# First attention of a two-layer transformer kernel: score steps of two key tiles, and a ScalarE loop over single heads

## What was changed

In the first attention a step now holds two key tiles (B = 2): 16 steps a head, with 4 chunks and two turns each, and four V products a step (two for each key tile) between the third and the fourth chunk, in the order that the second attention already had. AHEAD is 12 for both attentions (it was 8 in the first), and SHIFT stays 3, now in the larger steps. For both attentions ScalarE's loop body holds one head, where it held two, and the copy of the output goes to one buffer per unit. For the second attention (B = 1) the order of TensorE's work is the one of before.

```diff
--- before.py
+++ after.py
@@ -85,8 +85,9 @@
         self.U = units
         self.G = NC4 // units
         self.W = P // self.G
-        self.STEPS = units * NT
-        self.CH = self.STEPS * self.G
+        self.B = units
+        self.STEPS = units * NT // self.B
+        self.CH = self.STEPS * self.B * self.G
         self.MPS = 32 // self.STEPS
 
         self.terms = [(0, 0), (0, 1), (1, 0)]
@@ -179,7 +180,8 @@
     H, HD, G, W, U, STEPS, CH = sh.H, sh.HD, sh.G, sh.W, sh.U, sh.STEPS, sh.CH
     MCH, SLOTS, SBANKS, SHIFT = 32, 8, 3, 3
     TURNS = MCH + 1 + U
-    AHEAD = 12 if sh.MPS == 2 else 8
+    AHEAD = 12
+    B, QS, UNIT_STEPS = sh.B, sh.B * sh.G, NT // sh.B
     LEAD = MCH + AHEAD + 1
     with ExitStack() as ctx:
         sc = Scope(nc, ctx, prefix)
@@ -200,7 +202,7 @@
         row_max = sc.sb("row_max", [P, NT])
         max_parts = sc.sb("max_parts", [P, 2, NT], FP16)
         max_rows = sc.sb("max_rows", [2 * NT, P], FP16)
-        o_sb = [sc.sb(f"o_sb{i}", [P, BANK]) for i in range(2)]
+        o_sb = [sc.sb(f"o_sb{i}", [P, BANK]) for i in range(U)]
         rsum = sc.sb("rsum", [P, G, 4])
         ps_m = sc.ps("ps_m", [P, 2, 2 * BANK])
         ps_s = sc.ps("ps_s", [P, SBANKS, BANK])
@@ -226,7 +228,7 @@
         own_step = sc.sem("own_step")
         norm_step = sc.sem("norm_step")
         block = ctx.enter_context(nc.Block())
-        FREE_STEPS = SLOTS // G
+        FREE_STEPS = SLOTS // QS
 
 
 
@@ -235,7 +237,7 @@
         def round_turns(with_next, with_second):
             out = []
             for r in range(STEPS):
-                if U == 2 and r == NT + 2 - SHIFT:
+                if U == 2 and r == UNIT_STEPS + 2 - SHIFT:
                     out.append((r, "x", 0))
                 if r == STEPS - 1:
                     out.append((r, "x", U - 1))
@@ -391,7 +393,7 @@
                 else:
 
                     pe.wait_ge(o_copied, h * U + what + 2)
-                    src = o_sb[what if U == 2 else par]
+                    src = o_sb[what]
                     for c in range(4):
                         last = pe.transpose(ps_m[:, slot, c * P:(c + 1) * P], src[:, c * P:(c + 1) * P], ident[:, :])
                     last.then_inc(m_done, 1)
@@ -408,16 +410,18 @@
 
             def probs_v(h, par, s):
 
-                kt = s % NT
-                pe.wait_ge(exp_done, h * CH + (SBANKS + G * (s + 1)))
-                if kt == 0:
-
-                    pe.wait_ge(o_copied, h * U + (s // NT + 1))
+                pe.wait_ge(exp_done, h * CH + (SBANKS + QS * (s + 1)))
+                if s % UNIT_STEPS == 0:
+
+                    pe.wait_ge(o_copied, h * U + (s // UNIT_STEPS + 1))
                 if s == 0:
                     pe.wait_ge(v_in, h + 1)
-                for g in range(G):
-                    last = pe.matmul(ps_o[g * W:(g + 1) * W, :], vh[par][:, kt, :], probs[:, (s * G + g) % SLOTS, :],
-                                     start=(kt == 0), stop=(kt == NT - 1))
+                for b in range(B):
+                    kt = s % UNIT_STEPS * B + b
+                    for g in range(G):
+                        last = pe.matmul(ps_o[g * W:(g + 1) * W, :], vh[par][:, kt, :],
+                                         probs[:, (s * QS + b * G + g) % SLOTS, :],
+                                         start=(kt == 0), stop=(kt == NT - 1))
                 last.then_inc(pv_done, 1)
 
             def step(h, par, s, between, before, loads_of, after_v=False):
@@ -428,27 +432,17 @@
                     pe.wait_ge(maxrow_in[par], loads_of * ROWS_LOAD)
 
                 between = list(between)
-                if sh.tiled:
-                    late = between[2:] if after_v else []
-                    early = between[:2] if after_v else between
-                    for g in range(G - 1):
-                        score_chunk(h, par, s * G + g)
-                        if g < len(early):
-                            early[g]()
-                    if before:
-                        probs_v(*before)
-                    score_chunk(h, par, s * G + G - 1)
-                    for turn_now in late:
-                        turn_now()
-                    return
-                for g in range(G):
-                    score_chunk(h, par, s * G + g)
-                    if between:
-                        between.pop(0)()
-                while between:
-                    between.pop(0)()
+                late = between[2:] if after_v else []
+                early = between[:2] if after_v else between
+                for q in range(QS - 1):
+                    score_chunk(h, par, s * QS + q)
+                    if q < len(early):
+                        early[q]()
                 if before:
                     probs_v(*before)
+                score_chunk(h, par, s * QS + QS - 1)
+                for turn_now in late:
+                    turn_now()
 
             pe.sem_inc(pv_done, FREE_STEPS)
             if sh.tiled:
@@ -496,30 +490,33 @@
             act.reg_load(scale, exp_scale[0:1, 0:1].bitcast(I32))
 
             def exps(h, s):
-                for q in range(s * G, (s + 1) * G):
+                for q in range(s * QS, (s + 1) * QS):
                     act.wait_ge(s_done, h * CH + (q + 1))
-                    if q == s * G:
+                    if q == s * QS:
 
                         act.wait_ge(pv_done, h * STEPS + (s + 1))
                     act.activation(probs[:, q % SLOTS, :], ps_s[:, q % SBANKS, :], ACT.Exp,
                                    scale=scale).then_inc(exp_done, 1)
 
-            def copy_out(h, par, unit):
-
-                act.wait_ge(pv_done, h * STEPS + (FREE_STEPS + (unit + 1) * NT))
-                act.copy(o_sb[unit if U == 2 else par][:, :], ps_o[:, :]).then_inc(o_copied, 1)
-
-            def one(h, par, kind, loads):
+            def copy_out(h, unit):
+
+                act.wait_ge(pv_done, h * STEPS + (FREE_STEPS + (unit + 1) * UNIT_STEPS))
+                act.copy(o_sb[unit][:, :], ps_o[:, :]).then_inc(o_copied, 1)
+
+            def one(h, kind):
                 for s in range(1, STEPS):
                     exps(h, s)
-                    if s == NT:
-                        copy_out(h, par, 0)
+                    if U == 2 and s == UNIT_STEPS:
+                        copy_out(h, 0)
                 if kind != "last":
                     exps(h + 1, 0)
-                copy_out(h, par, U - 1)
+                copy_out(h, U - 1)
 
             exps(0, 0)
-            run_rounds(act, one)
+            with act.Fori(0, H - 2) as i:
+                one(i, "loop")
+            one(H - 2, "second last")
+            one(H - 1, "last")
 
         @block.vector
         def _(dve):
```

## What the kernel has to compute

```python
q = (x @ Wq.T).reshape(b, t, N_HEADS, HEAD_DIM)
kv_latent = x @ Wkv_down.T
k = (kv_latent @ Wk_up.T).reshape(b, t, N_HEADS, HEAD_DIM)
v = (kv_latent @ Wv_up.T).reshape(b, t, N_HEADS, HEAD_DIM)
scores = jnp.einsum('bqhd,bkhd->bhqk', q, k) * scale
attn = jax.nn.softmax(scores, axis=-1)
out = jnp.einsum('bhqk,bkhd->bqhd', attn, v)
```

## The kernel as it stood

| what | value |
|---|---|
| median of 3 runs | 2301.63 us (2300.85 to 2302.19) |
| the profiled execution | 2301.09 us, span 2299.2 us |
| TensorE busy | 1780.1 us (77%) |
| VectorE busy | 1447.6 us (63%) |
| ScalarE busy | 1107.0 us (48%) |
| score products of the first attention (L406) | 192.3 us, x512, 388 ns each |
| V products of the first attention (L419) | 277.8 us, x1024, 621 ns each |
| max products of the first attention (L382) | 170.4 us, x512, 418 ns each |
| reductions of the first attention (L534) | 311.5 us, x256, 1224 ns each |
| exponentials of the first attention (L504) | 294.6 us, x512, 597 ns each |

### Its profile

One profiled execution on the slowest core, in us unless ns is written; L12 is line 12 of the kernel. 1 busy time (PEld: TensorE's weight loads), 2 busy tenths in 40 slices (PEclk: granted clock), 3 DMA queues, 4 the chain that ended last, 5 costly groups with the idle time before them and its releaser, 6 DMA issues. The chain is left out here.

```text
span 2299.2 us, 35505 instructions
## 1 busy us (share of the span) xinstructions
PE 1780.1 (77%) x10196; PEld 786.8 (34%) x10196; DVE 1447.6 (63%) x2554; ACT 1107.0 (48%) x2198; POOL 424.2 (18%) x488
## 2 busy tenths in 40 slices
PE   3977999999999587378613599999999998567730
PEld 3952222222222487248611022222222222335630
DVE  5446666666661444756345989999999994474422
ACT  1532355555566243114201078888888888412310
POOL 1231000000000022147464200000000000017736
PEclk9987799999999798598856599999999999788965
DMA  4123011100100111315632110110101010004642
GB/s 179 34 53 96 28 29 29 28 14 14 28 14 1 40 31 32 139 28 173 121 99 62 21 32 17 26 23 20 29 17 29 21 23 2 19 6 117 149 87 63
DMA packets 87563, 113.39 MB, mean 49 GB/s; under 512 B 16609, under 2 KB 67041, under 8 KB 86706
## 3 DMA queue, kind: packets, MB, share of 16 engines
q1 hardware_dynamic: 74674, 86.12, 12.7%
q0 software_dynamic: 12800, 26.24, 6.3%
HBM read 72.26 MB, written 27.46 MB: 43 GB/s over the span
## 5 line engine op out<-in xcount | busy, mean ns | idle before, releaser
L534 DVE TENSOR_REDUCE a2s_half_max<-a2s_ps_m 128x1 f32<-128x1024 f32 x512 | 597.0, 1218 | 33.5 <-PE a2s_ps_m L382 29.3
L504 ACT ACTIVATE a2s_probs<-a2s_ps_s 128x512 f32<-128x512 f32 x1024 | 534.7, 603 | 169.3 <-PE a2s_ps_s L406 168.3
L534 DVE TENSOR_REDUCE a1s_half_max<-a1s_ps_m 128x1 f32<-128x1024 f32 x256 | 311.5, 1224 | 166.1 <-PE a1s_ps_m L382 165.3
L504 ACT ACTIVATE a1s_probs<-a1s_ps_s 128x512 f32<-128x512 f32 x512 | 294.6, 597 | 249.3 <-PE a1s_ps_s L406 241.0
L406 PE MATMUL a2s_ps_s<-a2s_sq,a2s_sk 64*128 64x512 f16 x1024 | 298.3, 387 | 19.7 <-ACT a2s_probs L504 18.2
L419 PE MATMUL a1s_ps_o<-a1s_probs,a1s_vh 128*64 128x512 f32 x1024 | 277.8, 621 | 0.4 <-ACT a1s_o_sb L510 0.2
L419 PE MATMUL a2s_ps_o<-a2s_probs,a2s_vh 128*32 128x512 f32 x2048 | 274.6, 608 | 0.8 <-ACT a2s_probs L504 0.7
L382 PE MATMUL a2s_ps_m<-a2s_mk,a2s_mq 64*128 64x512 f16 x1024 | 211.7, 402 | 56.8 <-DVE a2s_half_max L534 34.9
L406 PE MATMUL a1s_ps_s<-a1s_sq,a1s_sk 98*128 98x512 f16 x512 | 192.3, 388 | 3.7 <-ACT a1s_probs L504 3.7
L406 PEld LDWEIGHTS a2s_ps_s<-a2s_sq,a2s_sk 64*128 64x128 f16 x1024 | 74.8, 93 | 321.5 <-ACT a2s_probs L504 291.1
L382 PE MATMUL a1s_ps_m<-a1s_mk,a1s_mq 96*128 96x512 f16 x512 | 170.4, 418 | 14.8 <-DMA a1s_mk<-parts_k 8.2
(11 more groups left out here) (488 smaller groups left out, 2285.1 us busy)
## 6 DMA issues: line engine op xcount, KB each, us to landing
all_experts<-in_L_experts SPq DMA_DIRECT2D x1, 6144.0 KB, 20.4
m3g_x_in<-m3g_x_places SPq DMA_DIRECT2D x24, 256.0 KB
y_by_expert<-m3e_y SPq DMA_DIRECT2D x24, 256.0 KB, 3.2
m4g_x_in<-m4g_x_places SPq DMA_DIRECT2D x24, 256.0 KB, 3.2
y_by_expert<-m4e_y SPq DMA_DIRECT2D x24, 256.0 KB
all_experts<-in_L_w SPq DMA_DIRECT2D x1, 4104.0 KB
xn_rows<-all_xn SPq DMA_DIRECT2D x4, 1024.0 KB, 5.1
a2s_mq<-parts_q SPq DMA_DIRECT2D x128, 32.0 KB
```

The source lines that it names most:

```text
L504: act.activation(probs[:, q % SLOTS, :], ps_s[:, q % SBANKS, :], ACT.Exp, scale=scale).then_inc(exp_done, 1)
L534: dve.reduce_max(half_max[:, of, c // 2, c % 2:c % 2 + 1], ps_m[:, slot, :], AX.X).then_inc(m_used, 1)
```

## On the chip

Run time went down by 0.84%.

| | median us | runs | against the kernel before |
|---|---|---|---|
| before | 2301.24 (2299.4 to 2302.19) | 4 | |
| changed | 2281.43 (2280.02 to 2283.44) | 4 | 0.9916, 95% interval 0.9898 to 0.9933 |

A forecast was written before the change was run, and what follows sets the result against it. TensorE was taken to set the time in the first attention's heads. The terms summed as 28 - 4 - 5 - 4 + 4 = 19 us less, giving 2282 us, range 2266 to 2298 us.

The forecast's parts named there:

- The main term: First attention: one pair of fp16/fp32 passes fewer per two-tile step, 3.70 us instead of 3.96 us; 106 steps gain 28 us.
- The reason given for that price: TensorE, first attention: passing between fp16 and fp32 products costs about 0.25 us per pair of passes.
- ScalarE's stops: ScalarE's loop turn, first attention: two 3.29 us stops, holding TensorE 1.83 us each, go with a shorter body; 4 us gained.
- Steps without max products: Late seventh and eighth head: V products wait for the previous fourth chunk's exponential, 0.2 us each, 4 us lost.
- Steps with an output turn: First attention: where an output turn shares a step with two max turns, the third waits for VectorE; 0.4 us, 14 times, 5 us.
- the opening: VectorE-bound start of the first attention: four more max turns, and first three steps twice as long; 4 us lost.
- The rival of the forecast: First attention: four V products run no closer than two pairs, every step waits 0.15 us for exponentials; 2320 us; slower 0.04.

## Review

### Why the prediction was right, and where its steps were not

**The outcome.** Forecast were 2282 us and a gain of 19 us; measured were 2281.43 us and 19.8 us. The forecast time is met. The main term was right in kind and size, but the reasons given for it and for two smaller terms were not as told, one wait was missed, and the sum came out within 1 us by luck, since its errors cancel.

**The main cause, shown.** TensorE sets the time in the heads of the first attention. A step is one round of its work: chunks of score products, max products for the row maxima, and V products, which multiply the probabilities with V. Each time TensorE passes from score and max products (128 columns) to V products (64 columns) and back it loses about 0.25 us. With two key tiles in a step it passes half as often: a step of two key tiles takes 3.71 us, where two steps of one took 3.96 us. With everything else of the changed kernel kept and the V products given in two pairs, the step went back to 3.97 us, the first attention from 538.2 us to 561.9 us, and the kernel took 1.0051 times the time before instead of 0.9916. The forecast 0.26 us on 106 steps was 28 us. Measured are means of 3.964 us (two old steps) and 3.708 us (one new step), over 87 and 81 places without a stop, an output turn or a wait, so 0.256 us, and 27.1 us on 106 steps. That is the gross gain. With ScalarE's loop over single heads in both kernels, the first attention takes 549.2 us with steps of one key tile and 538.2 us with steps of two, 11.0 us net; the other 6.3 us of the 17.3 us come from ScalarE's loop.

**The reason given for that price was wrong.** It was put down to the types, fp16 and fp32. With probabilities and V in fp16 the entry took 0.31 us as before, and the way out 0.12 us beyond the streaming. The trace before already said so (timelines of TensorE):

```profile
437.81 0.38 PE L406 MATMUL a1s_ps_s<-a1s_sq,a1s_sk 98*128 98x512 f16 x1
438.12 0.23 PE L389 MATMUL a1s_ps_m<-all_ident_h,a1s_max_parts 128*32 128x128 f16 x1
...
678.36 0.39 PE L406 MATMUL a1s_ps_s<-a1s_sq,a1s_sk 98*128 98x512 f16 x1
678.59 0.60 PE L396 MATMUL a1s_ps_m<-all_ident,a1s_o_sb 128*128 128x128 f32 x4
679.02 0.38 PE L406 MATMUL a1s_ps_s<-a1s_sq,a1s_sk 98*128 98x512 f16 x1
```

The fp32 transposes over all 128 columns start 0.23 us after a score chunk, and the next chunk follows 0.43 us later with nothing on top of their four times 0.11 us. An fp16 product on 32 columns (`128*32`), with no change of type, starts 0.31 us after a score chunk, as the V products do. The Trainium skill, "TensorEngine Tiling (Array Packing)", section Key Properties, states that a change of tiling mode drains TensorE, while a change of tile within a mode does not. The runs agree: the second pair on the same halves of the columns adds only its own 0.86 us (1.87 us for two pairs, 1.01 us for one), and only the change from all 128 columns to fewer costs.

**ScalarE's stops: right that they go, wrong on the cause and on the size.** Two stops of 3.29 us at turns of ScalarE's loop were priced at 1.83 us each, the idle time that TensorE shows, and put down to a long loop body. They cost more: from one copy of the output to the next 34.16 us and 35.74 us where the same stretch otherwise takes 32.16 us, so 2.0 us and 3.6 us, 5.6 us together. With ScalarE's loop over single heads put alone into the kernel before, both stops were gone, the first attention was 6.3 us shorter and the kernel took 0.9977 times its time. After the second stop the granted clock fell as well (windows of TensorE in the kernel before; the columns are the window, its length, TensorE busy, granted clock, busy share of the DMA engines, GB/s):

```profile
516.00:518.00 2.00, 1.67 (x7) 0.93 0.01 4
518.00:520.00 2.00, 2.00 (x6) 0.50 0.00 0
520.00:522.00 2.00, 2.00 (x7) 0.72 0.36 109
522.00:524.00 2.00, 2.00 (x10) 1.00 1.06 258
```

The clock was at half, the lower of its two levels (1.2 GHz), for some 3 us after 1.83 us of idleness, which a count of idle time leaves out. The first stop, as long, has no such dip; why only one of them has it is open.

**ScalarE's loop, which the forecast priced at 4 us, decides whether the gain arrives.** The four combinations, against the kernel before:

| | two heads in ScalarE's loop | one head |
|---|---|---|
| steps of one key tile | 1 | 0.9977 (0.9967 to 0.9986) |
| steps of two key tiles | 1.0022 (1.0013 to 1.0032) | 0.9916 (0.9898 to 0.9933) |

Two key tiles alone shorten the first attention by 15.6 us and lengthen the second, whose work they leave as it was, by 16.1 us. (The 15.6 us are more than the 11.0 us above, since ScalarE's two stops in the first attention now cost 1.3 us together and not 5.6 us.) ScalarE's program has 64 instructions fewer ahead of the second attention's loop, and in its new place the body of that loop is fetched again at its turns: 21 packets on queue 14 between 1400 and 1800 us, none on it in the kernel before, and stops of about 2 us at the turns. With 64 empty instructions put ahead of the loop the packets vanish there, the second attention takes 653.1 us instead of 666.6 us, and the kernel 2287.66 us instead of 2301.74 us. The body of a single head shows no stop in either attention, neither in the changed kernel nor in the one before with that loop alone. That the body's length alone decides, as the forecast had it, falls with this: the same body, two heads long, stops in one place and not in the other. As built it has 294 instructions, that of one head 148. The Trainium skill, "Runtime: NRT & Kernel Launch", section Instruction fetch mechanics, states that instructions come in blocks of 256 (16 KiB), that an engine holds a window of two, and that a branch taken to outside of that window waits for a fetch. The effect of moving the loop by 64 instructions agrees with blocks at fixed places, since how many blocks 294 instructions touch depends on where they start. The size of a block is not borne out: a packet on queue 14 holds about 8 KB (0.17 MB in 21), and five single packets come for each turn. Where the borders lie relative to these loops no run here shows.

**The wait that was missed.** The last score chunk of a head and the first of the next share a PSUM bank. The new order makes them neighbours, and the second waits 0.86 us for the exponential of the first: six times 0.86 us and once about 0.5 us, 5.7 us. With the V products behind the fourth chunk the wait is gone and the first attention 7.1 us shorter. The trace before showed the V products between the two chunks; the forecast carried the rhythm inside a head over and didn't walk through its border.

**The smaller terms.** Steps without max products last 3.27 us instead of 3.10 us: 19 x 0.17 us = 3.2 us, forecast 4 us. There the forecast had the V products wait for the exponential of the chunk before. They don't; the fourth score chunk waits for the exponential that frees its bank:

```profile
695.74 0.82 PE L408 MATMUL a1s_ps_s<-a1s_sq,a1s_sk 98*128 98x512 f16 x3
696.82 0.39 PE L408 MATMUL a1s_ps_s<-a1s_sq,a1s_sk 98*128 98x512 f16 x1 [0.26 <-ACT a1s_probs L498]
697.14 1.94 PE L422 MATMUL a1s_ps_o<-a1s_probs,a1s_vh 128*64 128x512 f32 x8
```

Steps with an output turn (the transposes of a finished output) cost 0.70 us more than others, where one cost 0.44 us before: 14 x 0.26 us = 3.6 us, forecast 5 us. With these, -27.1 + 3.2 + 3.6 + 5.7 - 5.6 = -20.2 us; the first attention measures -17.3 us, so 2.9 us are left for the opening, for which 4 us were forecast, and the end; no run separates them, nor what the larger AHEAD does. The other 3.0 us of the 20.3 us between the two profiled spans lie outside the first attention, where TensorE's work is unchanged, in the size of the spread of the runs (3.4 us among those of the changed kernel).

**The rival of the forecast**, 2320 us by waits for exponentials in every step, did not come: steps with max products show no such wait. Apart from the passages between heads, it was real only where max products are missing, 0.26 us of idle TensorE in a step.

### What to carry to other kernels

Count how often TensorE changes between whole-width and column-tiled products, and group the tiled ones: here a change and back cost about 0.25 us in fp32 and little less in fp16, and one pair less in each of 106 steps brought 27.1 us gross, of which new waits and longer turns left 11.0 us. When chunks take banks in turn, walk through the border of a loop too: 64 chunks over three banks put the same bank twice in a row. And before a gain or a loss in a stage that the edit doesn't touch is called noise, look at the packets of the instruction queue in that stretch: here a loop body was fetched again at each turn because something ahead of it became shorter, and the short body never was.

### What the runs showed of the hardware that was not expected

- A loop body of ScalarE of two heads ran without stops in one place of the program and stopped for about 2 us at its turns when it stood 64 instructions earlier; total cost 14.1 us by the medians of the two kernels.
- The profile puts part of such stops down to an engine that had long been done ("<-PE a2s_ps_o"); the packets of queue 14 in the stretch point to the fetch.
- The price of a passage between whole-width and half-width products is nearly the same in fp16 as in fp32: 0.31 us to the first V product where 0.22 us is usual in both, and 0.12 us (fp16) or 0.15 us (fp32) on the way out.
- A stop of TensorE of 1.83 us was once followed by some 3 us at half clock, and once by none.
